# Twelve ScalarE copies per tile moved behind the decayed state, some asks shifted by a step

## The edit

The eight takes and four query placements of a tile leave the odd slots, ahead of decayed(t + 1), and go to a new function behind it, ahead of new_state(t + 1, 0), mostly at the end of odd steps. Takes stood at the ends of steps 40 to 43 and 7 to 10, and stand at those of 39, 40, 41, 43 and 7, 8, 9, 11; queries stood at steps 62, 1, 3, 5, and stand at 61, 63, 1, 3. The placements of values, which stood behind decayed already, move from steps 10, 12, 26, 28, 42, 44 to 5, 13, 25, 27, 37, 45. The last ask of each half tile comes a step earlier on TensorE, the first a step later. Nothing is added or left out.

```diff
 def ask_at(b):
-    return 2 * (BATCH * b + BATCH + 7)
-
-
-TAKES = ((81, 83, 85, 87), (15, 17, 19, 21))
+    return 2 * (BATCH * b + BATCH + 7) + {0: 2, PER_HALF - 1: -2}.get(b % PER_HALF, 0)
+
+
+TAKES_AFTER = ((39, 40, 41, 43), (7, 8, 9, 11))
...
-QUERIES_PE, QUERIES_ACT = 112, (-3, 3, 7, 11)
-PLACE_V = {2: ((1, 0), (1, 1))} | {STARTS[r] - 6 + 2 * b: ((r, b),) for r in range(2, NGRP) for b in range(B)}
+QUERIES_PE, QUERIES_AFTER = 112, (-3, -1, 1, 3)
+PLACE_V = {2: ((1, 0), (1, 1)), 5: ((2, 0),), 13: ((2, 1),), 25: ((3, 0),), 27: ((3, 1),), 37: ((4, 0),), 45: ((4, 1),)}
...
-                for s in range(4):
-                    if there(k - 1) and slot == TAKES[0][s]:
-                        take(k - 1, 0, s)
-                    if there(k - 2) and slot == TAKES[1][s]:
-                        take(k - 2, 1, s)
...
+
+            def behind_decayed(k, t):
+                for s in range(4):
+                    if there(k - 1) and t == TAKES_AFTER[0][s]:
+                        take(k - 1, 0, s)
+                    if there(k - 2) and t == TAKES_AFTER[1][s]:
+                        take(k - 2, 1, s)
                 for g in range(G):
-                    for j in (k - 1, k):
-                        if there(j) and 2 * STEPS * k + slot == absolute(j, QUERIES_ACT[g]):
-                            place_queries(j, g)
+                    if there(k - 1) and t == QUERIES_AFTER[g]:
+                        place_queries(k - 1, g)
+                    if there(k) and t == STEPS + QUERIES_AFTER[g]:
+                        place_queries(k, g)
+                if there(k - 1) and t in PLACE_V:
+                    for r, b in PLACE_V[t]:
+                        place_v(k - 1, r, b)
+                if there(k - 1) and there(k) and t == STEPS - 2:
+                    for b in range(B):
+                        place_v(k, 0, b)
...
                         for hh in range(2):
                             decayed(j, after, hh)
-                    if there(k - 1) and t in PLACE_V:
-                        for r, b in PLACE_V[t]:
-                            place_v(k - 1, r, b)
-                    if there(k - 1) and there(k) and t == STEPS - 2:
-                        for b in range(B):
-                            place_v(k, 0, b)
+                    behind_decayed(k, t)
```

## The computation

```python
kn = k / (norm(k) + 1e-06)
retrieved = einsum('bhij,bhj->bhi', S, kn)
delta = v - retrieved
S = tanh(beta[..., None] * S + delta[..., None] * kn[..., None, :])
Sq = einsum('bhij,bhj->bhi', S, q)
out = Sq * silu(Sq)
```

## Where the time went without the edit

| what | value |
|---|---|
| time, median of 3 runs | 1588.7 us (1587.86 to 1589.56) |
| the profiled execution's own time | 1589.91 us, span 1588.1 us |
| VectorE (DVE) busy | 1477.1 us, 93% |
| ScalarE (ACT) busy | 1402.4 us, 88% |
| TensorE (PE) busy, weight loads beside it | 1312.6 us, 83%; 1136.3 us, 72% |
| chain that ended last | DVE 74%, PE 11%, ACT 8%, issue 7% |
| mean granted TensorE clock | 0.956 of full speed |
| copies SQ from PSUM (takes) | 128, 238/257/261 ns min/median/max |
| placements of queries QBLK | 64, 453/466/472 ns |

### Profiler output for the unedited kernel

How to read it: one execution, slowest core, us unless ns; L and a number is a source line. 1 busy time by engine, 2 the same in 40 slices (tenths; PEclk the granted TensorE clock), 3 DMA queues, 4 the chain that set the end, 5 groups by cost and what they waited for, 6 DMA issues and landing times.

```text
span 1588.1 us, 40634 instructions
## 1 busy us (share of the span) xinstructions
PE 1312.6 (83%) x8252; PEld 1136.3 (72%) x8252; DVE 1477.1 (93%) x14359; ACT 1402.4 (88%) x5827; POOL 92.2 (6%) x176
## 2 busy tenths in 40 slices
PE   6678888888888888888888888888888888878877
PEld 6577777777767777776776777777677777667776
DVE  4699999999999999999999999999999999999983
ACT  3599899999999999999999999999999999999882
POOL 1100000000000000000000000000000000000000
PEclk9697699999999999999999999999999999998798
DMA  6504114050410405041040504104050410405000
GB/s 134 115 4 94 22 29 89 5 114 5 94 22 25 94 5 114 4 92 23 22 97 5 114 4 91 26 15 104 5 114 2 90 29 10 107 4 114 4 4 2
DMA packets 43499, 81.27 MB, mean 51 GB/s; under 512 B 23856, under 2 KB 32880, under 8 KB 37104
## 3 DMA queue, kind: packets, MB, share of 16 engines
q1 hardware_dynamic: 43248, 78.67, 22.5%
HBM read 75.43 MB, written 3.21 MB: 50 GB/s over the span
## 4 chain that ended last, share of the span: by engine, by line
DVE 74%; PE 11%; ACT 8%; issue 7%; POOL 0%; DVEq 0%; POOLq 0%; ACTq 0%
DVE PR L886 25%; DVE UU L905 17%; DVE WT L899 10%; DVE HG L848 8%; DVE QS L894 7%; ACT QS L657 3%; DVE DEL L886 3%; PE up L421 2%; PE acc_ps L442 2%; PE asked_ps L493 2%; ACT SR L664 2%; PE up L422 2%; ACT SQ L589 1%; PE turned_ps L481 1%; ACT HS L565 1%
## 5 line engine op out<-in xcount | busy, mean ns | idle before, releaser
L886 DVE CUSTOM_DVE_ANT_0 PR<-SR,KB 128x33 f32<-128x33 f32 x4096 | 621.9, 189 | 13.4 <-ACT SR L664 7.3
L664 ACT ACTIVATE SR<-UU 128x64 f32<-128x64 f32 x2048 | 523.7, 256 | 67.2 <-DVE UU L905 19.1
L657 ACT ACTIVATE QS<-SR,BN 128x32 f32<-128x32 f32 x2048 | 551.1, 318 | 23.6
L421 PE MATMUL up<-XT,WU 128*128 128x256 f32 (+1 forms) x1152 | 370.0, 405 | 189.8 <-DVE HG L848 186.4
L905 DVE TENSOR_TENSOR UU<-QS,WT 128x64 f32<-128x64 f32 x2048 | 451.4, 220 | 28.8 <-ACT QS L657 15.4
L899 DVE TENSOR_TENSOR WT<-KB,DEL 128x64 f32<-128x64 f32 x2048 | 448.2, 219 | 0.4 <-issue 0.2
L421 PEld LDWEIGHTS up<-XT,WU 128*128 128x128 f32 x1152 | 183.2, 200 | 268.4 <-DVE HG L848 261.6
L442 PE MATMUL acc_ps<-WD,HG 128*128 128x128 f32 x2048 | 338.8, 281 | 10.8 <-DVE HG L848 10.7
L442 PEld LDWEIGHTS acc_ps<-WD,HG 128*128 128x128 f32 x2048 | 315.6, 196 | 39.0 <-DVE HG L848 18.3
L886 DVE DVE_READ_ACCUMULATOR2_ANT DEL<- 128x1 f32 x4096 | 339.5, 83 | 0.9 <-issue 0.4
L422 PE MATMUL up<-CT,SEL 128*128 128x256 f32 (+1 forms) x1152 | 320.2, 361 | 0.0
(11 more groups left out here) (99 smaller groups left out, 662.8 us busy)
## 6 DMA issues: line engine op xcount, KB each, us to landing
KB<-key_rows SPq DMA_DIRECT2D x192, 264.0 KB, 9.7
KB<-key_rows SPq DMA_DIRECT2D x64, 198.0 KB, 3.7
KB<-key_rows SPq DMA_DIRECT2D x64, 66.0 KB, 2.1
key_rows<-KT SPq DMA_DIRECT2D x32, 66.0 KB, 2.2
WU<-in_w_up SPq DMA_DIRECT2D x4, 512.0 KB, 6.8
WD<-in_w_down SPq DMA_DIRECT2D x4, 512.0 KB, 7.5
XX<-in_x SPq DMA_DIRECT2D x32, 32.0 KB, 2.1
out_y<-X1OUT SPq DMA_DIRECT2D x32, 32.0 KB, 1.9
```

Source lines behind the costliest of these rows:

```text
L421: pe.matmul(to[:, cols], WU[:, e, :, :], XT[p % 2][:, both, :], start=True, stop=True)
L657: ins = act.activation(QS[:, 1, :, hh], half_of(SR, (t - 1) % RING, 1).rearrange("p (j g) -> p g j", g=2)[:, hh, :], ACT.Identity, scale=B ...
L664: act.activation(half_of(SR, t % RING, h), UU[:, h, :, :].rearrange("p j g -> p (j g)"), ACT.Tanh).then_inc(s_done, 1)
L886: ins = dve.tensor_tensor_reduce(PR[:, g, :], rows_of(SR, (t - 1) % RING, h)[:, hh, :], rows_of(KB, t, h)[:, hh, :], 1.0, 0.0, ALU.mult, A ...
```

## Forecast, written ahead of the run

The prediction took the recurrence between VectorE (93% busy) and ScalarE (88%) to bound the kernel. It summed 1588.7 - 7.8 (earlier last ask) - 7 (takes) to about 1574 us, between 1561 and 1586 us.

## Measured

Slower: a run takes 1.4% more time than it did.

The kernel became slower: 1612.0 us median of 4 runs (1605.26 to 1612.97) against 1588.8 us, a ratio of 1.0137 with a 95% interval of 1.0109 to 1.0165. The profiled execution took 1612.97 us with a span of 1611.1 us. The mean granted TensorE clock fell from 0.956 to 0.936.

A forecast was written before the change was run, and what follows sets the result against it.

The forecast's parts named there:

- VectorE and ScalarE bound the kernel: Whole span: the recurrence limits, VectorE busy 93% and ScalarE 88%, each waiting for the other's result within a step.
- The last ask a step earlier gives 7.8 us: Takes' wait for TensorE's last ask of the half tile, 7.8 us in 15 times: nearly all should end.
- A third of the takes' 20 us back, 7 us: Two sets of four takes in 16 tiles stretch steps by 20 us; moving them behind the decayed state returns 7 us.
- a copy of 0.21 us: Behind the decayed state: it let the next tanh start 0.12 us later without visible loss; a take has about as much room.
- Nothing from the queries: Queries cost perhaps 12 to 16 us before; no gain expected, as their 0.47 us is too long for the new room.
- The other side: Tanh of half 0: 12 takes and queries per tile each delay it 0.28 us or more, about 1593 us; slower 0.07.

## Looking back

### Why the prediction was wrong

It forecast 1574 us, faster, and the kernel took 1612.0 us. The main cause of the loss is TensorE's clock. A take is ScalarE's copy of a quarter of a half tile's answers out of PSUM, and an ask is TensorE's writing of answers there. The last take of each set now ends later, at step 43 or 11 behind the decayed state (QS). TensorE, which must have it before the first ask of the next half tile, waits 1.2 us ahead of step 44's asks in place of 0.9 us, and up to 1.4 us at step 12, where it had waited for no take. Behind 19 of the 26 such waits between 210 and 1400 us the granted clock falls from 2.4 to 1.2 GHz for about 3.4 us; in the kernel before it never fell in this time. At half speed TensorE comes late for the cell's output at step 14 and for a transpose at step 46, ScalarE waits for both in order, and steps 13 to 16 and 44 to 47 grow by 1.83 us per tile. Moving just this last take, 2 of 12 copies per tile, made the kernel before 1615.9 us from 1589.4. Giving TensorE superfluous matmuls that fill this wait brought the changed kernel from 1612.0 to 1593.3 us.

Point by point:

- **VectorE and ScalarE bound the kernel, and TensorE is one wait to be removed: this step failed.** The two engines do bound an ordinary step. But the chain of waits also runs from ScalarE's last take to TensorE and back to ScalarE. The prediction put a take that ends later at nothing on this way, without a reason; the runs showed 17 to 19 us, the clock's part of the loss.
- **The last ask a step earlier gives 7.8 us: right in kind, a little too large.** With the asks alone changed the kernel took 1583.4 against 1589.4 us, 6.0 us less, and in the changed kernel the takes' wait for TensorE shrank from 7.8 to 1.2 us.
- **A third of the takes' 20 us back, 7 us: wrong in sign, the other step that failed.** With the clock kept up, the changed kernel took 1593.3 us (TensorE's wait filled) and 1595.1 us (last take a step earlier), against 1582.4 us with the takes put back ahead of the decayed state: the new place costs 11 to 13 us. This alone would have put the time outside the stated 1561 to 1586 us. The prediction took a copy of 0.21 us over all 128 partitions for a measure, behind which the tanh started 0.12 us later. A take of 32 partitions that doesn't begin at the first one behaves otherwise. ScalarE's timeline after the change:

```profile
776.52 0.26 ACT L664 ACTIVATE SR<-UU 128x64 f32<-128x64 f32 x1
776.81 0.54 ACT L657 ACTIVATE QS<-SR,BN 128x32 f32<-128x32 f32 x2
777.37 0.26 ACT L589 COPY SQ<-asked_ps 32x128 f32<-32x128 f32 x1
777.65 0.26 ACT L664 ACTIVATE SR<-UU 128x64 f32<-128x64 f32 x1
```

  The take starts 0.56 us behind QS, when both its activations are done, and the tanh 0.28 us behind the take: 1.13 us from tanh to tanh. At step 41 before the change, with the take between tanh and QS, the same way took 1.01 us:

```profile
767.14 0.26 ACT L664 ACTIVATE SR<-UU 128x64 f32<-128x64 f32 x1
...
768.15 0.24 ACT L664 ACTIVATE SR<-UU 128x64 f32<-128x64 f32 x1
```

  An ordinary step without a copy has 0.86 us. There the tanh waits for VectorE's sum, which ends 0.83 us behind the last tanh, and starts 0.57 us behind QS. A take ahead of QS pushes QS back by its 0.28 us, but the tanh then follows QS by 0.45 us, so only 0.15 us are lost. A take behind QS uses up that slack by waiting for QS to end, and its whole 0.28 us comes on top. Added up over steps 7 to 12 and 38 to 43 of an inner tile, the way from tanh to tanh is 0.85 us longer than ordinary with the takes put back, and 1.53 and 1.61 us longer in the two kernels with takes behind; over 16 tiles that is 11 to 12 us, as measured.
- **Nothing from the queries: right.** With takes put back and queries and values left in the new places the kernel took 1582.4 us, 1.0 us below that with the asks alone, within their spread.
- **The other side, 1593 us because each moved copy delays the next tanh by its length: the effect is real for takes, and it was given too small a chance.** That its size was met, 1593 to 1595 us with the clock kept up, is in part luck: it counted the four queries of each tile as well, and the runs show about nothing for them. It isn't what made the time 1612 us.

By the runs the change adds up as follows: 6 us gained by the ask, about 1 us by the rest of the placements, 11 to 13 us lost by the place of the takes, 17 to 19 us lost by the clock: 1589 - 7 + 12 + 18 = 1612 us. The terms are differences along one chain of kernels, so that they add up is no further proof.

The Trainium skill, page "TensorE: Matmul & The Clock Gate", section "A second HAM failure mode: psum-queue depth-cycling", tells of a kernel in which short idle times between groups of matmuls are enough to bring the clock down again and again. By that rule the new waits are a danger although each is short; the trace agrees for 19 of the 26 waits of 1.20 to 1.37 us, and at the other 7 the clock stayed full. The same page of the Trainium skill, section "Part 1: The HAM clock gate (the "warmup" mystery)", has two speeds, 1.2 and 2.4 GHz; the trace agrees, with a granted clock of 1.00 or 0.50, and 0.89 only where a stretch held both.

### What to carry to other kernels

When work moves on one engine, follow the buffers that it frees to the engine that waits for them, and read that engine's idle time and granted clock at that spot, not its share of the span: TensorE was 83% busy before and after. If a wait of TensorE grows from 0.9 to 1.2 us, ask what the kernel pays if its clock falls behind it, and which in-order engine meets TensorE next; here filling the wait with superfluous matmuls was worth 18.7 us. The length of a wait alone doesn't tell: look at the granted clock behind it. To price a copy in a new place, take a row of the same copy with the same partitions there, or of its waits on both sides; another copy of about the same length may overlap where this one does not.

### What was not expected of the hardware

- The clock falls behind waits of 1.14 to 1.45 us ahead of the asks in an engine that is 83% busy, while a wait of 0.88 us at the same place never made it fall in the kernel before. But 7 of the 26 such waits in the changed kernel, up to 1.37 us, had no fall behind them, and with the asks alone changed TensorE waited 13 times 1.40 to 1.66 us for the gating at step 8 of a tile and the clock stayed full. So the length of the wait doesn't decide; what else does stays open.
- One fall costs more than the slower matmuls: between 210 and 1410 us ScalarE stood still for up to 1.8 us (cell output) and 1.2 us (transpose), as it has its instructions in one order.
- A take behind the decayed state whose rows begin at the first partition started 0.43 us behind QS, the next tanh 0.14 us behind it; those that begin at a later one had 0.56 and 0.28 us. Over the inner tiles of the changed kernel the medians are 0.44 and 0.15 against 0.56 and 0.28 us. Here is the first kind, from ScalarE's timeline after the change:

```profile
773.79 0.53 ACT L657 ACTIVATE QS<-SR,BN 128x32 f32<-128x32 f32 x2
774.22 0.24 ACT L589 COPY SQ<-asked_ps 32x128 f32<-32x128 f32 x1
774.36 0.25 ACT L664 ACTIVATE SR<-UU 128x64 f32<-128x64 f32 x1
```

  That the first partition is the cause was only read from the traces; no run varied it alone.
